# Pass 1 of a streamed cross attention: 22 of a chunk's 32 units of scores through ScalarE and 10 straight to VectorE, in place of 20 and 12

### Which function is being tuned?

```python
# x [2, 512, 512]; context [2, 8192, 384]; 16 heads of 32
q = layernorm(x) @ Wq.T + bq
k = context @ Wk.T + bk
v = context @ Wv.T + bv
attn = softmax(einsum('bihd,bjhd->bhij', q, k) / sqrt(32), axis=-1)
x = x + einsum('bhij,bjhd->bihd', attn, v) @ Wo.T + bo
# then a self-attention with tanh and sigmoid gates, and a quantised feed-forward network with a convolution
```

### What does the change do?

Two more units of a chunk, the second head pair of the second query tile in the second and fourth group of heads (n = 11 and n = 27), go through ScalarE. ScalarE then copies 22 units, VectorE reduces 10 and merges 11 pairs. As 11 is odd, the buffer of a merge alternates by `s * MERGES + k`. `fold` puts the results in place by runs of neighbouring units: 12 reductions and 6 copies in place of 2 and 1.

```diff
-        BY_ACT = [n % PAIRS == 0 or n // PAIRS % TPS == TPS - 1 for n in range(NS)]
+        MORE = [1 * PAIRS + 1 + g * TPS * PAIRS for g in range(1, G, 2)]
+        BY_ACT = [n % PAIRS == 0 or n // PAIRS % TPS == TPS - 1 or n in MORE for n in range(NS)]
         NA, ND = sum(BY_ACT), NS - sum(BY_ACT)
 
         SLOTS = [n % 3 for n in range(2 * NS - 1)] + [1]
         MERGES = NA // 2
+
+        def runs(kind):
+            units = [n for n in range(NS) if BY_ACT[n] == kind]
+            found = []
+            for g in range(G):
+                for pair in range(PAIRS):
+                    for q in range(TPS):
+                        n = (g * TPS + q) * PAIRS + pair
+                        if n in units:
+                            at = units.index(n)
+                            if found and found[-1][:2] == [g, pair] and found[-1][2] + found[-1][3] == q and found[-1][4] + found[-1][3] == at:
+                                found[-1][3] += 1
+                            else:
+                                found.append([g, pair, q, 1, at])
+            return found
+
+        RUNS = {kind: runs(kind) for kind in (True, False)}
...
-                    act.activation(copied[:, a // 2 % 2, a % 2, :], s_ps[SLOTS[s * NS + n]][:, :, :].rearrange("p e k -> p (e k)"),
+                    act.activation(copied[:, (s * MERGES + a // 2) % 2, a % 2, :], s_ps[SLOTS[s * NS + n]][:, :, :].rearrange("p e k -> p (e k)"),
                                    ACT.Copy).then_inc(s_copied, 1)
...
-                def merge(c, k, fresh):
+                def merge(c, s, k, fresh):
                     dve.wait_ge(s_copied, c * NA + (2 * k + 2 + COPY_CREDIT))
-                    unit, to = copied[:, k % 2, :, :], top[:, k, :, :]
+                    unit, to = copied[:, (s * MERGES + k) % 2, :, :], top[:, k, :, :]
...
-                    h = heads.rearrange("p (g u) n -> p g u n", g=G)
-                    dve.tensor_reduce(mx[:, b, :, 0, :, :].rearrange("p g q e -> p g (q e)"), h[:, :, 0:2 * TPS, 0:CH // 8],
-                                      AX.X, ALU.max).then_inc(mx_done, 1)
-                    dve.tensor_reduce(mx[:, b, :, 1, TPS - 1, :], h[:, :, 2 * TPS:2 * TPS + 2, 0:CH // 8],
-                                      AX.X, ALU.max).then_inc(mx_done, 1)
+                    for g, pair, q, count, at in RUNS[True]:
+                        dve.tensor_reduce(mx[:, b, g, pair, q:q + count, :].rearrange("p q e -> p (q e)"),
+                                          heads[:, 2 * at:2 * (at + count), 0:CH // 8], AX.X, ALU.max).then_inc(mx_done, 1)
                     dve.wait_ge(direct_merged, (b + 1) * NCH)
-                    dve.tensor_copy(mx[:, b, :, 1, 0:TPS - 1, :].rearrange("p g q e -> p g (q e)"),
-                                    top_direct[:, :, :].rearrange("p (g d) e -> p g (d e)", g=G)).then_inc(mx_done, 1)
-                    dve.wait_ge(mx_done, 3 * (b + 1))
+                    for g, pair, q, count, at in RUNS[False]:
+                        dve.tensor_copy(mx[:, b, g, pair, q:q + count, :], top_direct[:, at:at + count, :]).then_inc(mx_done, 1)
+                    dve.wait_ge(mx_done, (len(RUNS[True]) + len(RUNS[False])) * (b + 1))
```

More of the change, by code:

```diff
@@ L534, in chunk @@
                             while 2 * ready + 2 <= by_act(2 * y):
-                                merge(c, ready, cb == 0)
+                                merge(c, s, ready, cb == 0)
                                 ready += 1
```

### Where does the old version spend its time?

How to read it: one execution, slowest core, us unless ns; L and a number is a source line. 1 busy time by engine, 2 the same in 40 slices (tenths; PEclk the granted TensorE clock), 3 DMA queues, 4 the chain that set the end, 5 groups by cost and what they waited for, 6 DMA issues and landing times. The chain is left out here.

```text
span 2585.7 us, 38436 instructions
## 1 busy us (share of the span) xinstructions
PE 2372.3 (92%) x12100; PEld 1168.9 (45%) x12103; DVE 2267.8 (88%) x2233; ACT 1998.3 (77%) x2205; POOL 304.3 (12%) x318
## 2 busy tenths in 40 slices
PE   6999999979999994999999999999999997939696
PEld 3655555545555551333333333333333334723272
DVE  3799999999999997999999999999999996780487
ACT  3788888868888884898989898989899882348274
POOL 1122212222222201200000000000000002001000
PEclk9999999989999995999999999999999998969897
DMA  4334334333334324788878887888878774557000
GB/s 187 122 136 156 122 134 155 137 120 125 134 137 155 122 98 122 185 186 195 182 194 187 192 185 192 189 197 180 190 190 186 177 155 128 195 170 176 1 1 33
DMA packets 222990, 389.46 MB, mean 151 GB/s; under 512 B 22945, under 2 KB 121505, under 8 KB 213665
## 3 DMA queue, kind: packets, MB, share of 16 engines
q1 hardware_dynamic: 213680, 321.26, 41.3%
q0 software_dynamic: 9216, 67.11, 14.0%
HBM read 205.71 MB, written 115.47 MB: 124 GB/s over the span
## 5 line engine op out<-in xcount | busy, mean ns | idle before, releaser
L795 ACT ACTIVATE a_pr<-a_sps 128x1024 f32<-128x1024 f32 x1024 | 992.7, 1022 | 132.6 <-PE a_sps L714 131.1
L835 DVE TENSOR_TENSOR a_total<-a_pr,a_total 128x1024 f32<-128x1024 f32 x880 | 1015.4, 1227 | 35.7 <-ACT a_pr L795 34.9
L383 ACT ACTIVATE c_copied<-c_sps 128x1024 bf16<-128x1024 f32 x640 | 634.7, 1024 | 161.2 <-PE c_sps L442 147.3
L714 PE MATMUL a_sps<-a_qs,a_ks 98*128 98x512 f32 x2048 | 615.0, 422 | 15.6 <-DMA a_ks<-keys_low 11.3
L714 PEld LDWEIGHTS a_sps<-a_qs,a_ks 98*128 98x128 f32 x2048 | 345.9, 188 | 489.3 <-ACT a_pr L795 428.3
L727 PE MATMUL a_ops<-a_pr,a_v 128*32 128x512 f32 x4096 | 546.5, 606 | 0.1
L480 DVE TENSOR_REDUCE c_direct<-c_sps 128x2 f32<-128x1024 f32 x384 | 459.5, 1216 | 22.6 <-PE c_sps L442 21.2
L489 DVE TENSOR_TENSOR c_top<-c_copied,c_top 128x2048 bf16<-128x2048 bf16 x300 | 364.0, 1214 | 0.7 <-ACT c_copied L383 0.7
L416 PE MATMUL c_pps<-context_parts,context_wk 128*128 128x512 f32 x1152 | 335.2, 418 | 20.6 <-DVE c_kl L474 14.0
L422 PE MATMUL c_pps<-context_wv,context_parts 128*128 128x512 f32 x1152 | 336.0, 418 | 0.0
L442 PE MATMUL c_sps<-c_kh,context_qh 32*128 32x512 f32 x2048 | 292.4, 503 | 28.3 <-DVE c_direct L480 24.9
(11 more groups left out here) (195 smaller groups left out, 1342.0 us busy)
## 6 DMA issues: line engine op xcount, KB each, us to landing
a_ks<-keys_high SPq DMA_DIRECT2D x512, 128.0 KB, 3.3
a_last_total<-a_pr POOLq DMA_DIRECT2D x64, 1024.0 KB, 8.1
keys_high<-c_kh SPq DMA_DIRECT2D x32, 1024.0 KB, 4.4
keys_low<-c_kl SPq DMA_DIRECT2D x32, 1024.0 KB, 6.7
values<-c_vs SPq DMA_DIRECT2D x32, 1024.0 KB, 8.0
a_ks<-keys_low SPq DMA_DIRECT2D x256, 128.0 KB, 3.5
a_v<-values SPq DMA_DIRECT2D x128, 256.0 KB, 4.9
context_cx<-in_context SPq DMA_DIRECT2D x32, 768.0 KB, 4.2
```

The lines of the kernel that those rows point to most:

```text
L383: act.activation(copied[:, a // 2 % 2, a % 2, :], s_ps[SLOTS[s * NS + n]][:, :, :].rearrange("p e k -> p (e k)"), ACT.Copy).then_inc(s_cop ...
L714: last = pe.matmul(s_ps[SLOTS[u]][:, e, :], ks[:, s, j, t * P:(t + 1) * P], qs[:, r, j, :], start=True, stop=True)
L795: act.activation(pr[:, place(u), :, :], s_ps[SLOTS[u]][:, :, :], ACT.Exp).then_inc(exp_done, 1)
L835: dve.tensor_tensor(part, pr[:, place(u), :, :], part, ALU.add).then_inc(summed, 1)
```

### What were the times without the change?

| | before |
|---|---|
| median time of 3 runs | 2586.35 us (2585.82 to 2586.70) |
| profiled execution: its own time / its span | 2587.63 us / 2585.7 us |
| busy over the span | TensorE 92%, VectorE 88%, ScalarE 77%, GpSimd 12% |
| mean granted TensorE clock | 0.959 of full speed |
| pass 1, from the first store of keys to the last | 77.3 to 970.5 us |
| scores copied by ScalarE (L383) | 640 x 1.02 us |
| scores reduced by VectorE (L480) | 384 x 1.22 us |
| merges (L489) | 300 x 1.21 us |

### What did the forecast say?

Pass 1 was taken as bound by a near tie of VectorE and TensorE. A gain of 21 us, less 5 for late copies and 5 for longer folds, left 11 us: 2575 us, range 2561 to 2592.

### What happened to the run time?

Change in run time: +1.7%.

The change made the kernel slower: 2630.27 us median (2628.89 to 2631.55) against 2586.52 us for the kernel before on the same chips. The ratio is 1.0166, with a 95% interval of 1.0152 to 1.018. The profiled span is 2629.8 us, 44.1 us more than before.

What follows compares the result with a forecast made beforehand.

Steps and rivals of the forecast that it cites:

- Step 1: Pass 1, kernel before: of 300 us VectorE is busy 295.4 and TensorE 292.9, a near tie; ScalarE has 47 us free.
- Step 2: Steady chunks of pass 1: VectorE 1.1 to 1.2 us lighter, chunk about 0.7 us shorter, 20 us over some 28 chunks.
- The floor of 27.6 us: Pass 1: limit TensorE's matmuls set on a chunk's fall, read from the first chunk with its cheap merges.
- Step 3: Around the two new units, late ScalarE copies hold a PSUM slot: 0.15 us a chunk, 5 us in all.
- Step 4: Fold: maxima over 22 units instead of 20 and eighteen small instructions instead of three, twice on VectorE's path, cost 5 us.
- The way to the other side: Every chunk: uneven order leaves ScalarE 0.7 us late, whole gain goes; with longer folds about 2592 us; slower given 0.18.

### Why was the prediction wrong?

**The main cause.** VectorE executes one fixed order of reductions, merges and low keys. The change took work out of some cycles and added some in others, and did not reorder the rest. By the start-to-start times of VectorE (1.13 us for a reduction or a merge, 0.66 us for the low keys), cycles 4 to 7 and 12 to 15 of a chunk's 16 fell from 6.3 to 5.2 us of work and cycles 8 to 11 rose from 7.4 to 8.6 us, while TensorE needs about 6.8 us for four cycles. So VectorE, lighter in sum, idled for want of scores (20.8 us of the 300 us from 200 to 500 us, instead of 4.1 us), and then delivered late what the others waited for: merges, which free ScalarE's copy buffers, and the low keys, which free a projection bank. ScalarE's copies waited 0.9 us twice a chunk for a merge, never before; a chunk rose from 28.3 to 29.7 us. Two of VectorE's merges a chunk were also held up by GpSimd. The same 22 and 10 units, with two merges issued one cycle earlier and the low keys ahead of the merges, took 2600.5 us against 2630.3 us with the order as the change left it: 30 of the 44 us came back by VectorE's order alone. With GpSimd's pieces placed away from merges as well, the kernel took 2579.4 us, 0.9976 of the kernel before (0.9967 to 0.9986). That is the whole loss and 6 us more.

**Step 1, the bounds of the kernel before: VectorE and TensorE nearly tied, ScalarE with room.** It held. (By its rows two chunks take 56.6 us, not 56.7; nothing hangs on it.) With two copies more a chunk on ScalarE in the kernel before (271.4 instead of 252.6 us busy of 300), the time stayed at 2586.3 us, ratio 1.0000.

**Step 2, VectorE gets lighter by 1.1 to 1.2 us a chunk and the chunk falls by 0.7 us, for 20 us in all.** This step failed. VectorE's busy time did fall, from 295.4 to 277.1 us of 300, but the chunk rose by 1.4 us. The sum subtracted work from a busy total, as if VectorE could always be doing something; the gaps of the new order were not looked for. The size is not borne out either: in the best order that was run a steady chunk took 28.0 us on average, 0.3 us less than before, and the shortest 27.7 us. The floor of 27.6 us was read from the first chunk of the kernel before, whose merges are copies of 0.68 us; after the change that chunk took 28.4 us. The last chunk, which was to give 1 us more, gave nothing: from its store of keys to the fold it took 28.7 us instead of 28.6 us.

**Step 3, late copies cost 0.15 us a chunk, 5 us in all.** That copies come late was right, the mechanism wrong. It was put down to ScalarE's own load, three copies and one evacuation in two cycles of TensorE, 3.6 us against 3.5 us. ScalarE did such a run in the kernel before:

```profile
450.84 2.95 ACT L383 ACTIVATE c_copied<-c_sps 128x1024 bf16<-128x1024 f32 x3
453.69 0.59 ACT L375 ACTIVATE c_vs<-c_pps 128x512 f32<-128x512 f32 x1
```

It takes 3.44 us from start to end, so it fits, and two copies more a chunk cost nothing there (step 1). After the change the copies were late because they waited for merges. And removing that wait alone, with a third copy buffer, gave 2621.3 us, 9 us back: TensorE's wait for the low keys grew from 6.5 to 15.9 us in its place. A chunk rose by 1.4 us in place of this term and the gain together.

**Step 4, the longer fold, the reduction of the running maxima at the end of each batch, costs 5 us.** It held: 4.3 us (16.2 instead of 14.0 us, and 15.8 instead of 13.7 us).

**The way to the other side** that was named, ScalarE late by 0.7 us a chunk so that TensorE waits for its slots, for 2592 us, had the sign but not the cause, and stopped at a lost gain. That a lighter VectorE can make a chunk longer than it was before was not considered, though it could be read ahead: counting each cycle's reductions and merges in the new order shows the empty cycle 13 and eight instructions in cycles 8 to 11 where there were seven.

**What stays open.** Whether the split of 22 and 10 units is itself worth anything: the order that made it 6 us faster than the kernel before was not tried with 20 and 12 units, so those 6 us may be the order's. How much of the loss is GpSimd's and how much the order's: placing GpSimd's pieces away from merges gave 6.6 us in one order and 21.2 us in the other, and the pieces ran at other times of the chunk in the two runs. Nor was it tried whether a better order reaches 27.6 us; in the fastest run some pairs of score units still take 0.8 to 1.0 us instead of 0.5 us.

### What carries over to other kernels?

When work moves between two engines of a hand-ordered pipeline, compare the work of each engine by stretch of the loop (here four cycles) with the pace of the engine that sets it, not only by total; a lighter engine that is bunched can lengthen the loop. Move what stands behind the removed instructions up with the change, above all what frees a buffer. If a wait is taken away and a like one appears at the next product of the same engine, suspect that engine's order, and take the first wait for a symptom: here the third buffer gave 9 of 44 us back, the new order 30.

### What did the runs show of the hardware?

A piece of GpSimd (SBUF to SBUF, 128x512 f32, 1.28 us) holds up a VectorE merge that starts under it (two SBUF inputs, bf16) until it has ended. After the change, the piece and the merge of one such meeting, from the two engines' timelines:

```profile
479.31 1.27 POOL L125 TENSOR_TENSOR context_parts<-context_cx,context_parts 128x512 fp32r<-128x512 f32 x1 [2.20 <-DVE c_top L508]
```

```profile
480.20 1.47 DVE L508 TENSOR_TENSOR c_top<-c_copied,c_top 128x2048 bf16<-128x2048 bf16 x1
```

The piece ends at 480.58 us and the merge at 481.67 us, 1.09 us later; 1.09 us also in the same chunk's other meeting (471.76 + 1.50 against 472.17), and 1.08 us for the merge of 1.96 us in the run with two merges earlier (464.75 + 1.96 against 465.63). All 42 such meetings of these two runs between 200 and 500 us end 1.07 to 1.09 us after the piece. That is nearly a whole merge each time, whatever part of the piece was left. A reduction from PSUM that runs beside a piece keeps its 1.22 us (at most 1.23 us in 200 to 500 us of the same run). The Trainium skill, "SBUF — State Buffer", section "SBUF: two separate sides", says of the port pair that VectorE and GpSimd share that it is an exclusive lock, held for a whole instruction, which a VectorE operation with two SBUF inputs contends for. The trace agrees with that rule: 1.07 to 1.09 us from the end of the piece to the end of the merge.

In the kernel before no merge between 200 and 500 us took over 1.3 us. The three pieces a chunk stood where reductions or low keys followed, and the change moved merges under them without touching a line of GpSimd's program.
